# The eight down-weight loads of a fused attention and expert kernel, issued from SyncE's queue and no longer from ScalarE's

## The diff under test

All eight loads of `wd` move from ScalarE's queue to SyncE's, each with the waits that guard its place. Loads 0 to 3 stand after the transposes of the last batch's fourth step, load 4 after all attention steps, loads 5 to 7 after the store of the last batch's result and ahead of the load of `FS`. Load 5 no longer names the wait for the heads, since the store before it waits for the same result, and SyncE waits for `s_wdlo` at 5 before load 7. Both conversions of expert 7's weights move from the third tile to the second.

```diff
--- before.py
+++ after.py
@@ -456,6 +456,9 @@
                     eng.wait_ge(s_olo, n * 2 + (h - 3))
                     transpose(onT[:, h, :, :], on[:, h, :], s_oT_in[h])
 
+            def load_wd(e):
+                eng.dma_start(WDRAW[e], wd[e]).then_inc(s_wd_in[e], 16)
+
             def beside(b, g):
 
                 first, last = isinstance(b, int) and b == 0, isinstance(b, int) and b == B - 1
@@ -468,6 +471,13 @@
                     if g == 2:
                         eng.wait_ge(s_gu_split, 4 * (B - 1))
                         load_gu(0, 1)
+                    if g == 3:
+                        eng.wait_ge(s_gu_split, 4 * NE - 2)
+                        load_wd(0)
+                        eng.wait_ge(s_proj, 4 * NU)
+                        load_wd(1)
+                        load_wd(2)
+                        load_wd(3)
                     return
                 if g == 2:
                     eng.wait_ge(s_proj, b * 16 + 16)
@@ -493,6 +503,9 @@
             load_gu(1, 1)
             eng.wait_ge(s_xT_out, 16 * (B - 1))
             steps(eng, step)
+            eng.wait_ge(s_gu_split, 4 * NE)
+            load_wd(4)
+
 
             def load(u, j):
 
@@ -532,6 +545,11 @@
             for j in range(4):
                 load(0, j)
             store_s(B - 1)
+            load_wd(5)
+            eng.wait_ge(s_wd_pool, 1)
+            load_wd(6)
+            eng.wait_ge(s_wdlo, 5)
+            load_wd(7)
             eng.wait_ge(s_s_out, 16 * B + 16)
             eng.dma_start(FS, s_dram.rearrange("(p t) d -> p t d", p=P)).then_inc(s_fin_s_in, 16)
             tiles(eng, tile)
@@ -957,9 +975,6 @@
                 wq_hi(g)
 
 
-            def load_wd(e):
-                eng.dma_start(WDRAW[e], wd[e]).then_inc(s_wd_in[e], 16)
-
             def wd_hi(e):
 
                 eng.wait_ge(s_wd_in[e], 16)
@@ -1074,22 +1089,8 @@
                 exponentials(b, g, 1)
                 squares(b, g, 0)
                 squares(b, g, 1)
-                if isinstance(b, int) and b == B - 1 and g == 3:
-                    eng.wait_ge(s_gu_split, 4 * NE - 2)
-                    load_wd(0)
-                    eng.wait_ge(s_proj, 4 * NU)
-                    load_wd(1)
-                    load_wd(2)
-                    load_wd(3)
-                if isinstance(b, int) and b == B - 1 and g == NG:
-                    eng.wait_ge(s_gu_split, 4 * NE)
-                    load_wd(4)
                 if isinstance(b, int) and b == B - 1 and g == NG + 1:
                     wd_hi(1)
-                    eng.wait_ge(s_wd_pool, 1)
-                    load_wd(6)
-                    eng.wait_ge(s_heads_out, 2 * NU)
-                    load_wd(5)
 
             eng.wait_ge(s_lam_ready, 4)
             project_hi(0, -1, 0)
@@ -1120,9 +1121,6 @@
                     wd_hi(5)
                 if isinstance(i, int) and i == 1:
                     wd_hi(6)
-                    eng.wait_ge(s_wdlo, 5)
-                    load_wd(7)
-                if isinstance(i, int) and i == 2:
                     wd_hi(7)
 
             tiles(eng, tile)
```

## What the kernel has to compute

```python
x = L0_attn_hidden_states            # 8 x 256 x 256, f32
xn = _layernorm(x)
# attention with 16 query and 8 key heads of 128, taken in pairs
p = softmax(causal(q1 k1^T)) - lam * softmax(causal(q2 k2^T))
o = rmsnorm(p @ v) * subln_w * (1 - LAMBDA_INIT)
s = o @ out_w.T + out_b
# 8 experts, top 2 of each token
for e in range(8):
    h = silu(xn @ w_in_gate[e].T) * (xn @ w_in_up[e].T)
    y = h @ w_out[e].T               # 704 -> 256, the down projection
    out = out + routes[:, e] * y
g = silu(out + bias)
return x + s * g
```

## Where the time went without the edit

| what | before |
|---|---|
| median of 3 runs | 786.54 us (784.17 to 787.78) |
| profiled execution | 784.17 us, span 782.4 us |
| TensorE matmul busy | 645.0 us, 82% |
| VectorE busy | 526.1 us, 67% |
| ScalarE busy | 457.8 us, 59% |
| GpSimd busy | 209.0 us, 27% |
| granted TensorE clock, 535 to 540 us | 0.59 |
| granted TensorE clock, 560 to 600 us | 1.00 |
| TensorE busy, 560 to 600 us | 40.00 us |

### One profiled run, no edit

How to read it: one execution, slowest core, us unless ns; L and a number is a source line. 1 busy time by engine, 2 the same in 40 slices (tenths; PEclk the granted TensorE clock), 3 DMA queues, 4 the chain that set the end, 5 groups by cost and what they waited for, 6 DMA issues and landing times.

```text
span 782.4 us, 17996 instructions
## 1 busy us (share of the span) xinstructions
PE 645.0 (82%) x5461; PEld 508.6 (65%) x5462; DVE 526.1 (67%) x1190; ACT 457.8 (59%) x1344; POOL 209.0 (27%) x196
## 2 busy tenths in 40 slices
PE   0734579499999999999999998468999999999910
PEld 0633468388988988898888887343666666666610
DVE  5897567388888898888989899436543443434426
ACT  2923455588898989989899898326323222232201
POOL 3591777311111111121111111140211111111124
PEclk9977888699999999999999999678999999999965
DMA  9601466358346364463544755968776555555484
GB/s 311 268 8 67 89 136 130 88 71 169 74 94 159 60 146 105 84 168 74 131 111 89 161 93 130 247 141 230 123 128 119 113 113 122 109 119 112 99 297 171
DMA packets 222852, 102.87 MB, mean 131 GB/s; under 512 B 205984, under 2 KB 210336, under 8 KB 222560
## 3 DMA queue, kind: packets, MB, share of 16 engines
q1 hardware_dynamic: 216912, 84.78, 49.7%
q0 software_dynamic: 3744, 10.27, 4.1%
q10 hardware_dynamic: 2160, 7.36, 2.8%
HBM read 37.55 MB, written 16.29 MB: 69 GB/s over the span
## 4 chain that ended last, share of the span: by engine, by line
PE 47%; issue 16%; DVE 12%; ACT 9%; POOL 9%; DMA 5%; SPq 1%; DVEq 0%; POOLq 0%; ACTq 0%
PE PS L703 15%; PE PS L704 15%; PE PS L705 15%; POOL xrow_dram L605 4%; DMA WK<-WK 3%; POOL rm L651 2%; POOL WK L630 2%; ACT WK L1037 1%; ACT WK L1010 1%; ACT WK L1051 1%; DVE WK L1232 1%; DMA GU<-in_x 1%; ACT WK L984 1%; DVE GU L1539 1%; ACT GU L1061 1%
## 5 line engine op out<-in xcount | busy, mean ns | idle before, releaser
L703 PE MATMUL PS<-W,WK 128*128 128x256 f16 (+1 forms) x579 | 161.3, 279 | 24.8 <-DVE WK L1232 13.6
L704 PE MATMUL PS<-W,WK 128*128 128x256 f16 (+1 forms) x579 | 161.4, 279 | 0.0
L705 PE MATMUL PS<-W,WK 128*128 128x256 f16 (+1 forms) x579 | 161.3, 279 | 0.0
L703 PE MATMUL PS<-WK 128*128 128x128 f16 (+1 forms) x448 | 118.7, 265 | 49.1 <-DVE WK L1232 30.1
L704 PE MATMUL PS<-WK 128*128 128x128 f16 (+1 forms) x448 | 118.9, 265 | 0.0
L705 PE MATMUL PS<-WK 128*128 128x128 f16 (+1 forms) x448 | 118.8, 265 | 0.0
L984 ACT ACTIVATE WK<-PS,qkb 128x256 f16<-128x256 f32 x192 | 82.2, 493 | 53.3 <-PE PS L705 52.6
L703 PE MATMUL PS<-WK,W 128*128 128x256 f16 x384 | 107.5, 280 | 0.9 <-DVE W L1186 0.9
L704 PE MATMUL PS<-WK,W 128*128 128x256 f16 x384 | 107.3, 279 | 0.0
L705 PE MATMUL PS<-WK,W 128*128 128x256 f16 x384 | 107.0, 279 | 0.0
L1010 ACT ACTIVATE WK<-PS,ngm 128x128 f32<-128x128 f32 (+1 forms) x256 | 103.8, 447 | 1.3 <-DVE ngm L1349 1.3
(11 more groups left out here) (187 smaller groups left out, 1440.3 us busy)
## 6 DMA issues: line engine op xcount, KB each, us to landing
stage<-in_wgu SPq DMA_DIRECT2D x16, 704.0 KB, 4.4
GU<-in_wqkv SPq DMA_DIRECT2D x4, 1024.0 KB, 14.0
GU<-y_dram SPq DMA_DIRECT2D x8, 512.0 KB, 7.2
WK<-WK SPq DMA_TRANSPOSE x206, 2.8
stage<-in_wd ACTq DMA_DIRECT2D x4, 768.0 KB, 4.6
W<-in_wd ACTq DMA_DIRECT2D x4, 768.0 KB, 6.6
GU<-in_x SPq DMA_DIRECT2D x4, 512.0 KB, 8.7
s_dram<-WK SPq DMA_DIRECT2D x8, 256.0 KB, 2.4
```

The lines of the kernel that those rows point to most:

```text
L703: nc.tensor.matmul(o, ah, bh, start=first, stop=False, **kw)
L704: nc.tensor.matmul(o, al_, bh, start=False, stop=False, **kw)
L705: return nc.tensor.matmul(o, ah, bl, start=False, stop=last, **kw)
```

## Measured

| | before | after |
|---|---|---|
| median | 785.48 us (783.96 to 787.78, 6 runs) | 793.83 us (792.05 to 796.14, 6 runs) |
| profiled execution | 784.17 us, span 782.4 us | 794.25 us, span 792.5 us |
| TensorE matmul busy | 645.0 us | 645.5 us |
| VectorE, ScalarE busy | 526.1, 457.8 us | 526.5, 457.9 us |

A forecast was written before the change was run, and what follows sets the result against it. TensorE was taken as the bound, waiting where the change acts and busy without a gap from about 544 us. The sum +7.5 + 2 - 1 = 8.5 us on 786.5, less for a high median, gave 794 us, range 787.5 to 799.

The forecast's parts named there:

- SyncE waits for expert 4's halves until about 540.6 us, and FS goes out only then: SyncE, before the tiles: waits for expert 4's low half until 538.84 + 1.76 = 540.6 us, then issues load 7, FS, transposes.
- The down matmuls of the first tile slip from 543.74 to about 551.5 us: TensorE, tile 0: hidden transposes land late behind FS, so the down matmuls slip by 7 to 8 us.
- 541.4 + 8.9 + 1: Landing of tile 0's hidden transposes on SyncE's queue, with 8.9 us for the FS load: about 551.5 us.
- the landing time of 4.6 us: SyncE's queue before the change: transposes behind the FS load landed 4.6 us after issue, just as FS was done.
- The longer gap costs 2 us more of clock: TensorE after its longer wait in tile 0: half clock again, 2 us more.
- The head stage gains 0 to 2 us, 1 in the sum: Last attention head: down-weight loads start about 1.5 us earlier on SyncE, transposes queue behind four; gain 0 to 2 us.
- Load 7 ahead of the transposes adds to it: SyncE's queue before tile 0: load 7 also stands ahead of the hidden transposes, about 3.3 us alone by size.
- The queue looks ordered, so the transposes are held by what stands ahead of them in it: SyncE's queue at tile 0: transposes land only after the FS load ahead of them, which took 8.9 us.
- Nothing is won back later: TensorE from about 544 us: busy without a gap until the last tiles, so lost time is not won back.
- the allowance for a high median: Whole kernel: the starting 786.5 us may sit high, so the forecast is put at 794 us.

## Review

### Why the prediction was right in its time, and where its steps were off

The cause of the loss is that SyncE, in its fixed order, waits until 540.4 us for expert 4's low half before it sends the 2 MB load of FS (the attention result), which is needed only at the very end, so that FS occupies the DMA engines for the 9 us in which the transposes of the first tile's hidden rows are needed. The same wait put alone into the kernel before, ahead of FS, gave 795.65 us against 783.64; behind FS it gave 784.91 us against 783.70. No other part of the change is needed for it. With the load of expert 7's down weights (load 7), its wait and its conversions put back and the seven other loads left on SyncE's queue, the kernel took 783.48 us against 783.64.

- *SyncE waits for expert 4's halves until about 540.6 us, and FS goes out only then.* This held: 540.76 us.
- *The down matmuls of the first tile slip from 543.74 to about 551.5 us.* They started at 551.71 us, 7.97 us late, against a forecast of 7 to 8 us. The terms given for it, 541.4 + 8.9 + 1, make 551.3 and not 551.5; FS, sent at 540.76 us, took 9.4 us, and the second transpose landed 1.3 us behind it, at 551.48 us. In the kernel before it landed 1.3 us behind FS too, at 543.44 us, just before TensorE was ready for it at 543.55 us; the landing time of 4.6 us that the prediction used was the median of five transposes.
- *The longer gap costs 2 us more of clock.* The down matmuls at the 0.50 clock took 1.73 us more than before (3.60 against 1.87), and the next tile some 0.7 us more; 2.5 us in all, by 10.44 us of slip at the sixth activation (570.98 against 560.54) less 7.97. The Trainium skill, TensorE: Matmul & The Clock Gate, section What's actually happening, gives 1.2 GHz for an idle engine and 2.4 GHz for a busy one; the 0.50 after the gap and the 1.00 of the tiles from 560 us on in the kernel before agree.
- *The head stage gains 0 to 2 us, 1 in the sum.* No gain was measured: with all loads but load 7 moved the ratio to before was 1.0006 (0.9982 to 1.0031), though 1 us (0.13%) lies inside that interval. In the profiled pair the earlier issue, 493.14 against 495.06 us, made the transposes of the last head land hardly sooner: TensorE went on at 506.82 us against 506.94 us after a longer wait, 8.89 against 7.71 us, and was 0.23 us ahead at the third gate and up tile. Four loads of 768 KB filled the DMA engines whoever issued them: their busy share was 1.09 and 0.92 in the two stretches of 5 us from 500 us, and 0.99 and 1.00 before. Whether they bring a little stays open: from an earlier start of TensorE, at 488.96 us in the kernel before, to this one at 506.94 us it was 16.3 and 16.4 us in two of the four profiled kernels with these loads on SyncE's queue, and 17.7 to 18.6 us in the seven other profiles.
- *Load 7 ahead of the transposes adds to it.* The prediction gave it 3.3 us by its size but put no time for it into its sum. It does add when it stands there without FS: with FS sent at its old time and the wait and load 7 behind it the kernel took 787.48 us, 0.59% above before, where the wait by itself in that place made 0.15%. With FS late, it makes no difference that the medians show whether load 7 is ahead of FS in SyncE's queue (794.49 us) or in ScalarE's queue 2.5 us behind the issue of FS (795.65 us). It was in flight beside the transposes both times, so its own share is not known.
- *The queue looks ordered, so the transposes are held by what stands ahead of them in it.* The time was right and the reason given for it too narrow. With FS in ScalarE's queue at the same moment (540.54 us) and only the transposes in SyncE's, TensorE still waited 11.40 us, until 552.10 us, and the kernel took 794.66 us. What holds them up is what is in flight on the same 16 engines, the 2 MB of FS and the 768 KB of load 7; the transposes landed after both.
- *Nothing is won back later.* TensorE is busy without a gap from there to the last tiles, and the spans differ by 10.1 us. The medians differ by 8.35 us; the profiled execution of before was the lower end of its first three runs.

That the total of 794 us came within 0.2 us of the measured 793.83 is luck on top of a mechanism that held. By the profiled pair the slip was 7.97 us, with 0.2 us won ahead of it already counted, and the clock 2.5 us: 10.4 us where the sum had 7.5 + 2 - 1 = 8.5, and the spans differ by 10.1. The medians differ by only 8.35 us, and the six runs of the kernel before in that comparison lie high: their median is 785.48 us, those of its later groups are 783.64, 783.70 and 784.72 us. The sum also started from 786.5 us, 1 us above 785.48, and the allowance for a high median, a guess, took about 1 us off again.

### What to carry to other kernels

Before a wait is put into an engine's stream of DMA issues, list everything that stands behind it: a cheap wait for one load can push a bulk transfer that nobody needs yet onto the moment when small urgent ones are due. Send bulk loads that are needed late ahead of that moment: the same wait cost 12.0 us ahead of the 2 MB load and 1.2 us behind it. Another queue did not protect the small transfers here (794.66 us with the load in another queue, 795.65 us in the same). Taking the issues of seven loads off ScalarE brought nothing measurable (783.48 us against 783.64), in a stage that waits for the transfers themselves.

### What was not expected of the hardware

- Bulk loads from one queue held up transposes in another. With the 2 MB load sent from ScalarE's queue and the transposes from SyncE's, the first transpose was issued 0.07 us after that load and landed 2.6 us after it, near 551.2 us. A 768 KB load that ScalarE issued 2.4 us after the first transpose still landed before it, at 550.7 us. SyncE's queue took 6.33 us to issue the third transpose, which is 1.2 us when nothing is in the way.
- In the same run, from 545 to 547.5 us, the two queues had almost equal numbers of packets, 73 and 63, but 0.98 MB and 0.02 MB. That fits engines that take packets of the two queues in turn, and packets of 13 KB against 0.3 KB (0.98 MB / 73, 0.02 MB / 63). The Trainium skill, DMA: Bandwidth & Descriptors, section Queues, rings and completion order, says that each engine goes round the queues with work packet by packet, and its section on issuing engines that transfers of different engines end up on the same 16 DMA engines; that stretch agrees with both. It is the only one with equal numbers: from 547.5 to 550 us it was 141 packets against 412, and from 540 to 545 us 70 against none of the transposes, which turns of one packet do not explain; what else holds them there was not tried.
- With the 2 MB load written into ScalarE's program behind two conversions, ScalarE issued it at 534.50 us although these conversions began only at 535.07 and 536.44 us. Where a DMA shall start with an event, it needs a wait for that event.
